# Experts' second layers as split passes by columns, in a two-layer decoder kernel

### What does this kernel compute?

```python
def _L1_ffn_ref(x, router_w, router_b, lang_w, lang_b, w1, b1, w2, b2):
    ...
    router_probs = jax.nn.softmax(router_logits, axis=-1)
    top_p, top_i = jax.lax.top_k(router_probs, TOP_K)          # 2 of 8
    top_p = top_p / top_p.sum(axis=-1, keepdims=True)
    h = jax.nn.gelu(jnp.einsum('bsd,edh->bseh', x, w1) + b1, approximate=False)   # d 128, h 512
    expert_out = jnp.einsum('bseh,ehd->bsed', h, w2) + b2
    sel = jnp.take_along_axis(expert_out, top_i[..., None], axis=2)
    return (top_p[..., None] * sel).sum(axis=2)
...
x = x + _L1_ffn_ref(_layernorm(x, axis=-1), L1_ffn_router_w, ...)
```

### What was edited?

Experts 4 to 7 of the first batch and all eight of the second have their second layer computed by columns: GpSimd splits the weights in two halves, ScalarE and VectorE split the gelu's output, and TensorE makes three 512-column passes per chunk with features on the output's partitions. VectorE multiplies the sum by the gate, which now has to lie along the columns: the transposed gates go to DRAM and come back broadcast to all partitions. GpSimd sums the units of a batch; TensorE turns the sum (all units but the last) and the last unit back into rows, and VectorE adds them to x. In the feed-forward stage the turns of batch 1 (F) and of batch 0 (for D) come one chunk later, and an expert's weight split and a bias row move. The last projection of D moves behind the first hidden passes of M. Buffers of the attention stages are laid into one arena and reused, and some semaphores are merged.

```diff
 F_ITEMS = [
-    ("x_add", "X", 1), ("stats", "F", 1), ("chunk", 3), ("hat", "F", 1), ("chunk", 4), ("turnx", "F", 1),
-    ("chunk", 5), ("split", "F", 1), ("F_gate", 1), *chunks(6, 10), ("F_split", 1, 0), ("chunk", 10),
-    ("F_split", 1, 1), ("chunk", 11), ("F_out", 0), ("chunk", 12), ("stats", "D", 0), ("chunk", 13), ("hat", "D", 0),
-    ("chunk", 14), ("turnx", "D", 0), ("chunk", 15), ("split", "D", 0), ("chunk", 16), ("keys", "D", 0),
+    ("x_add", "X", 1), ("stats", "F", 1), ("chunk", 3), ("hat", "F", 1), ("chunk", 4), ("chunk", 5),
+    ("turnx", "F", 1), ("chunk", 6), ("split", "F", 1), ("F_gate", 1), *chunks(7, 10), ("F_split", 1, 0),
+    *chunks(10, 12), ("F_out", 0), ("stats", "D", 0), *chunks(12, 14), ("hat", "D", 0), ("F_split", 1, 1),
+    ("chunk", 14), ("turnx", "D", 0), ("chunk", 15), ("F_bias", 1), ("split", "D", 0), ("chunk", 16), ("keys", "D", 0),
...
-M_LATE = {2 * i: items for i, items in enumerate(late_chain(1), 1)}
-M_ITEMS = [("x_add", "D", 1), *late_d[15]]
+M_CHAIN_ITEMS = late_chain(1)
+M_LATE = {2 * i: items for i, items in enumerate(M_CHAIN_ITEMS[1:], 1)}
+Y_OUT = {NE * NM - 2: [("y_out", 0, 0)], NE * NM: [("y_out", 0, 1)], B * NE * NM - 4: [("y_out", 1, 0)]}
+W2_AT = [2, 4, 6, 8, 12, 14, 16, 18]
+M_ITEMS = [("x_add", "D", 1), *M_CHAIN_ITEMS[0], *late_d[15]]
 for n in M_PAIRS:
-    M_ITEMS += [("pair", n), *(late_d[16] if n == 2 else []), *M_LATE.get(n, [])]
+    M_ITEMS += [("pair", n), *(late_d[16] if n == 2 else []), *M_LATE.get(n, []), *Y_OUT.get(n, [])]
...
+        U0 = 4
+        M_ROWS = U0 * NM
+        W2_ORDER = [*range(U0, NE), *range(U0)]
...
+            def store(b):
+                sp.dma_start(t["out"][b].rearrange("(n p) d -> p n d", p=P), x[b][:]).then_inc(stored, 16)
+
             for b in range(B):
-                sp.wait_ge(y_added, NE * (b + 1))
-                sp.dma_start(t["out"][b].rearrange("(n p) d -> p n d", p=P), x[b][:]).then_inc(stored, 16)
+                sp.wait_ge(m_gT, b + 1)
+                sp.dma_start(t["g_rows"][b], gT[b][:]).then_inc(g_out, 16)
+                sp.wait_ge(g_out, 16 * (b + 1))
+                for u in range(max(NE * b, U0), NE * (b + 1)):
+                    i = u - U0
+                    if i >= 4:
+                        sp.wait_ge(y_added, u - 3)
+                    load(g_bc[i % 4][:], t["g_rows"][b][u % NE:u % NE + 1].to_broadcast((P, S)), g_ld[i % 4])
...
+            def w2_split(i):
+                e = W2_ORDER[i]
...
+                g.tensor_tensor(flat(w2_hi[e][:]), M_w2[:, e], const("ones", 1).to_broadcast((P, HID)),
+                                ALU.mult).then_inc(w2_hi_s, 1)
+                pool.wait_ge(w2_hi_s, i + 1)
+                g.tensor_tensor(flat(w2_lo[e][:]), M_w2[:, e], flat(w2_hi[e][:]), ALU.subtract).then_inc(w2_ready, 1)
...
+                pool.wait_ge(y_added, u + 1)
...
+                g.tensor_tensor(y_sum[:], y_sum[:], y_part[u % 2][:], ALU.add).then_inc(y_summed, 1)
...
             def m_gelu(n):
-                gelu(F_CHUNKS + n, bank[M_H[n % 2]], ACT.Gelu, M_b1[:, n % (NE * NM):n % (NE * NM) + 1])
...
+                a.activation(h_full[n % 4][:], bank[M_H[n % 2]], ACT.Gelu,
+                             bias=M_b1[:, n % (NE * NM):n % (NE * NM) + 1]).then_inc(h_gelu, 1)
+                if n >= M_ROWS and n % 2:
+                    act.wait_ge(h_gelu, F_CHUNKS + n + 1)
+                    act.wait_ge(y_mm, F_CHUNKS + n - 3)
+                    a.copy(h_hi[n % 4][:], h_full[n % 4][:]).then_inc(h_hi_act, 1)
...
+            def high_half(n):
...
+                v.tensor_copy(h_hi[n % 4][:], h_full[n % 4][:]).then_inc(h_hi_dve, 1)
+
+            def low_half(n):
...
+                v.tensor_tensor(h_lo[n % 4][:], h_full[n % 4][:], h_hi[n % 4][:], ALU.subtract).then_inc(h_lo_s, 1)
...
+            def columns_unit(u):
...
+                v.tensor_tensor(dst[:], bank[M_Y[u % 2]], g_bc[i % 4][:], ALU.mult).then_inc(y_added, 1)
...
+            def m_pair(n):
+                if n % NM == 0:
+                    unit(n // NM - 1)
+                for m in range(max(n + 2, M_ROWS), min(n + 4, M_CHUNKS)):
+                    halves(m)
+
+            def y_add(b, part):
+                dve.wait_ge(y_turned, 2 * b + part + 1)
...
+                v.tensor_tensor(x[b][:], tiled(bank[M_T[part]]), x[b][:], ALU.add).then_inc(x_added, 1)
...
             def m_output(n):
...
-                output(F_CHUNKS + n, M_w2[:, u % NE, (n % NM) * P:(n % NM + 1) * P], M_Y[u % 2], n % NM == 0,
-                       n % NM == NM - 1)
+                if u < U0:
+                    return output(F_CHUNKS + n, M_w2[:, e, m * P:(m + 1) * P], M_Y[u % 2], m == 0, m == NM - 1)
+                if m == 0:
+                    pe.wait_ge(w2_ready, W2_ORDER.index(e) + 1)
+                pe.wait_ge(h_hi_act if n % 2 else h_hi_dve, (n - M_ROWS) // 2 + 1)
+                mm(y, w2_hi[e][:, m, :], h_hi[i][:], m == 0, False)
+                mm(y, w2_lo[e][:, m, :], h_hi[i][:], False, False)
+                pe.wait_ge(h_lo_s, n - M_ROWS + 1)
+                mm(y, w2_hi[e][:, m, :], h_lo[i][:], False, m == NM - 1).then_inc(y_mm, 1)
+
+            def m_turn(b, part):
...
+                src = y_part[(NE * (b + 1) - 1) % 2] if part else y_sum
+                for i in range(NT):
+                    last = nc.tensor.transpose(tile_of(M_T[part], i), src[:, i * P:(i + 1) * P], ident)
+                last.then_inc(y_turned, 1)
...
-            project(2 * HEADS - 1)
+
             def m_pair(n):
 
                 for m in range(n + 2, min(n + 4, M_CHUNKS)):
                     m_hidden(m)
+                if n == 2:
+                    project(2 * HEADS - 1)
                 m_output(n)
                 m_output(n + 1)
...
             follow(do, M_ITEMS)
+            m_turn(1, 1)
```

More of the change, by code:

```diff
@@ L91 @@
     8: [("x_add", "X", 0)], 9: [("stats", "F", 0)], 10: [("hat", "F", 0)], 11: [("turnx", "F", 0)],
[L92 removed]
+    12: [("split", "F", 0), ("F_gate", 0)], 14: [("F_split", 0, 0)], 15: [("F_split", 0, 1), ("F_bias", 0)]}
 X_FILL = [[("hidden", 0)], [("hidden", 1)], [("chunk", 0)], [("chunk", 1)], [("chunk", 2)]]
 F_ITEMS = [
[L95 to L98 removed]
+    ("x_add", "X", 1), ("stats", "F", 1), ("chunk", 3), ("hat", "F", 1), ("chunk", 4), ("chunk", 5),
+    ("turnx", "F", 1), ("chunk", 6), ("split", "F", 1), ("F_gate", 1), *chunks(7, 10), ("F_split", 1, 0),
+    *chunks(10, 12), ("F_out", 0), ("stats", "D", 0), *chunks(12, 14), ("hat", "D", 0), ("F_split", 1, 1),
+    ("chunk", 14), ("turnx", "D", 0), ("chunk", 15), ("F_bias", 1), ("split", "D", 0), ("chunk", 16), ("keys", "D", 0),
     ("chunk", 17), ("values", 0), ("queries", 16), ("chunk", 18), ("chunk", 19), ("queries", 17), ("chunk", 20), ("chunk", 21),
@@ L145, in build @@
         VAL_AT = W_AT + 4 * KB2
-        sb("arena", [P, (VAL_AT + 4 * KB2) // 4])
+        PROB_AT = VAL_AT + 4 * KB2
+        Q_AT = PROB_AT + 2 * prob_bytes
+        KEY_AT = Q_AT + 6 * KB2
+        sb("arena", [P, (KEY_AT + 4 * SX * 4) // 4])
         def at(name, shape, offset, dt=F32):
@@ L209, in build @@
         X_r0, X_bias = sb("X_r0", [P, H]), sb("X_bias", [P, P])
-        k_hi, k_lo = ([sb(f"k_{n}{b}", [P, SX], F32R) for b in range(B)] for n in ("hi", "lo"))
+        k_hi, k_lo = ([at(f"k_{n}{b}", [P, SX], KEY_AT + (2 * b + k) * SX * 4, F32R) for b in range(B)]
+                      for k, n in enumerate(("hi", "lo")))
         c_tok, c_hi, c_lo = sb("c_tok", [C, B, P]), sb("c_hi", [C, B, P], F32R), sb("c_lo", [C, B, P], F32R)
@@ L215, in build @@
         w_hi, w_lo = ([sb(f"w_{n}{p}", [P, P], F32R) for p in range(2)] for n in ("hi", "lo"))
-        q_hi, q_lo = ([sb(f"q_{n}{p}", [P, S], F32R) for p in range(2)] for n in ("hi", "lo"))
-        q_full = [sb(f"q_full{p}", [P, S]) for p in range(2)]
-        probs = [sb(f"probs{p}", [P, NT, SX]) for p in range(2)]
+        q_full = [at(f"q_full{p}", [P, S], Q_AT + p * KB2) for p in range(2)]
+        q_hi, q_lo = ([at(f"q_{n}{p}", [P, S], Q_AT + (2 + 2 * p + k) * KB2, F32R) for p in range(2)]
+                      for k, n in enumerate(("hi", "lo")))
+        probs = [at(f"probs{p}", [P, NT, SX], PROB_AT + p * prob_bytes) for p in range(2)]
         pT_hi, pT_lo = ([at(f"pT_{n}{k}", [P, S], PT_AT + (2 * k + m) * KB2, F32R) for k in range(NT + 1)]
@@ L232, in build @@
             for k, n in enumerate(("w1_hi", "w1_lo")))
+        free_slots = [PT_AT + i * KB2 for i in (1, 3, 5, 7, 8, 9)] + [VAL_AT + KB2, VAL_AT + 3 * KB2]
+        w2_hi = [at(f"w2_hi{e}", [P, NM, P], free_slots[e], F32R) for e in range(NE)]
+        w2_lo = [at(f"w2_lo{e}", [P, NM, P], XW_AT + e * KB2, F32R) for e in range(NE)]
+        h_hi = [at(f"h_hi{i}", [P, S], Q_AT + i * KB2, F32R) for i in range(4)]
+        h_lo = [at(f"h_lo{i}", [P, S], KEY_AT + i * SX * 4, F32R) for i in range(4)]
+        g_bc = [at(f"g_bc{i}", [P, S], PROB_AT + i * KB2) for i in range(4)]
+        y_sum = at("y_sum", [P, S], PROB_AT + prob_bytes)
```

(203 more changed lines are left out.)

6 lines of the change are left out of this document (3 added, 3 removed).

### What did one profiled run look like?

How to read it: one execution, slowest core, us unless ns; L and a number is a source line. 1 busy time by engine, 2 the same in 40 slices (tenths; PEclk the granted TensorE clock), 3 DMA queues, 4 the chain that set the end, 5 groups by cost and what they waited for, 6 DMA issues and landing times.

```text
span 510.6 us, 8998 instructions
## 1 busy us (share of the span) xinstructions
PE 487.3 (95%) x3156; PEld 416.5 (82%) x3156; DVE 309.5 (61%) x877; ACT 282.0 (55%) x599; POOL 158.2 (31%) x226
## 2 busy tenths in 40 slices
PE   3999999999999999998899999999999999999997
PEld 2787888889888888787787787777767788999996
DVE  5367878777688787733536767686788323652111
ACT  1346676765566766556346555556455347474442
POOL 4225333433533436511532534445351010100000
PEclk9999999999999999999999999999999999999999
DMA  8900000000000021002600000000000000000000
GB/s 217 311 25 1 1 2 1 1 2 1 0 1 2 2 61 33 0 2 75 185 1 1 21 22 23 0 22 22 21 1 2 1 1 1 1 0 22 1 1 22
DMA packets 17586, 14.18 MB, mean 28 GB/s; under 512 B 2915, under 2 KB 14469, under 8 KB 17541
## 3 DMA queue, kind: packets, MB, share of 16 engines
q1 hardware_dynamic: 17541, 13.60, 9.8%
HBM read 13.07 MB, written 0.52 MB: 27 GB/s over the span
## 4 chain that ended last, share of the span: by engine, by line
PE 76%; DVE 12%; ACT 6%; issue 3%; POOL 2%; DMA 1%; DVEq 0%; ACTq 0%; POOLq 0%
PE psum L1334 66%; PE psum L1520 6%; DVE pT_lo L1119 3%; PE psum L1566 3%; DVE neg_max L1096 2%; ACT pT_hi L774 2%; PE psum L1345 1%; DVE xhat L880 1%; ACT h_full L646 1%; DVE bn L869 1%; ACT probs L765 1%; DVE x L1064 1%; POOL rstd L448 1%; DMA x<-x_dram 1%; ACT L646 1%
## 5 line engine op out<-in xcount | busy, mean ns | idle before, releaser
L765 ACT ACTIVATE probs<-psum,neg_max 128x592 f32<-128x592 f32 (+4 forms) x128 | 82.2, 643 | 84.6 <-DVE neg_max L1096 84.4
L1096 DVE TENSOR_REDUCE neg_max<-psum 128x1 f32<-128x592 f32 (+4 forms) x128 | 80.0, 627 | 39.3 <-PE psum L1334 38.0
L492 POOL TENSOR_SCALAR probs<-probs,rdenom 128x589 f32<-128x589 f32 x64 | 49.0, 765 | 93.3 <-DVE rdenom L1113 93.3
L1334 PE MATMUL psum<-k_hi,q_hi 128*128 128x296 f32 (+1 forms) x192 | 70.5, 367 | 2.2 <-ACT probs L765 1.9
L1119 DVE TENSOR_TENSOR pT_lo<-psum,pT_hi 128x512 fp32r<-128x512 f32 (+1 forms) x80 | 53.1, 681 | 25.9 <-ACT pT_hi L774 25.6
L646 ACT ACTIVATE h_full<-psum,M_b 128x512 f32<-128x512 f32 x64 | 43.7, 688 | 45.3 <-PE psum L1334 44.6
L1334 PEld LDWEIGHTS psum<-M_w,h_full 128*128 128x128 f32 x512 | 62.1, 192 | 2.7
L1334 PE MATMUL psum<-M_w,h_full 128*128 128x128 f32 x512 | 62.3, 275 | 0.0
L1334 PE MATMUL psum<-k_hi,q_lo 128*128 128x296 f32 (+1 forms) x192 | 58.6, 305 | 0.0
L1334 PE MATMUL psum<-k_lo,q_hi 128*128 128x296 f32 (+1 forms) x192 | 58.6, 305 | 0.0
L1334 PE MATMUL psum<-z_hi,w_hi 128*128 128x512 f32 x120 | 55.9, 466 | 0.9 <-ACT h_full L646 0.8
(11 more groups left out here) (240 smaller groups left out, 930.5 us busy)
## 6 DMA issues: line engine op xcount, KB each, us to landing
M_w<-M_w_dram SPq DMA_DIRECT2D x8, 256.0 KB, 2.8
F_W1e<-F_W1e_dram SPq DMA_DIRECT2D x4, 256.0 KB, 2.8
F_W2e<-F_W2e_dram SPq DMA_DIRECT2D x4, 256.0 KB, 3.1
x<-x_dram SPq DMA_DIRECT2D x2, 256.0 KB, 3.1
X_WqT<-X_WqT_dram SPq DMA_DIRECT2D x1, 512.0 KB, 7.5
X_WkT<-X_WkvT_dram SPq DMA_DIRECT2D x1, 512.0 KB, 8.8
X_WvT<-X_WkvT_dram SPq DMA_DIRECT2D x1, 512.0 KB, 5.6
X_Wo<-X_Wo_dram SPq DMA_DIRECT2D x1, 512.0 KB, 6.8
```

The source lines that it names most:

```text
L492: g.tensor_scalar(probs[hd.p][:, i, 0:S + C], probs[hd.p][:, i, 0:S + C], rdenom[:, hd.p, i:i + 1], 1.0, ALU.mult, ALU.mult).then_inc(prob ...
L765: a.activation(dst, src, ACT.Exp, bias=neg_max[:, hd.p, i:i + 1], accum_out=sums[:, hd.p, i:i + 1]).then_inc(exp_done, 1)
L1096: v.tensor_reduce(neg_max[:, hd.p, i:i + 1], scores, axes, ALU.max, negate=True).then_inc(max_ready, 1)
L1334: return nc.tensor.matmul(out, lhsT, rhs, start=start, stop=stop, skip_group_check=True)
```

### What were the times without the change?

| | |
|---|---|
| median of 3 runs | 511.12 us (511.1 to 512.3) |
| profiled execution, its own time | 512.39 us |
| its span | 510.6 us |
| TensorE (PE) busy | 487.3 us, 95% |
| VectorE (DVE) busy | 309.5 us, 61% |
| ScalarE (ACT) busy | 282.0 us, 55% |
| GpSimd (POOL) busy | 158.2 us, 31% |
| granted TensorE clock | 1.0 of full speed |

### Did it help?

The edit hardly moved the run time (+0.26%).

The kernel took 513.5 us (median; 511.1 to 515.87) against 512.18 us for the kernel before in the same comparison: ratio 1.0026, 95% interval 1.0014 to 1.0038. It is a quarter of a per cent slower. The forecast was 506.7 us, with a range up to 511.5, so the time lies 2 us outside.

What follows compares the result with a forecast made beforehand. The prediction took TensorE's own instructions to bound the experts' stage at the kernel's end. Its terms, -9 - 2.5 - 0.5 + 1.6 + 1 + 5, gave -4.4 us, or 506.7 us, range 501.5 to 511.5.

Steps and rivals of the forecast that it cites:

- Fewer passes: Experts' stage: six more 512-column passes replace sixteen fp32 records in 24 of 32 pairs; 9 us less counted.
- Turns one chunk later in the feed-forward stage: Feed-forward stage: one more chunk of work ahead covers most of TensorE's 1.47 and 1.77 us waits; 2.5 us less.
- The last projection behind hidden passes: The last head's projection now has hidden passes ahead of it; about 0.5 us less.
- Four groups of transposes: Added on the path: four groups of four transposes at about 0.4 us each; 1.6 us more.
- Longer tail: After the last pass, product, transposes and add follow one after another in place of four row operations; 1 us more.
- Late chain of the second batch against VectorE and ScalarE: Pairs 14 to 34: about 11 us of VectorE and four table loads; part stops TensorE, 5 us more.
- the price of VectorE's work: Experts' stage, per pair: two low halves, one high half, half a gating product; about 2.3 of 2.8 us on VectorE.
- The forecast's way to the other side: VectorE sets the pace of all 24 pairs at 3.1 us, taking back 7 us: 513.5 us; slower given 0.11.

### Why was the prediction wrong?

The change made the kernel slower by a ratio of 1.0026 (1.0014 to 1.0038) where 4.4 us less were forecast. The main cause is one that the forecast put at nothing: GpSimd's splits of the second-layer weights collide with VectorE operations that TensorE waits for. With the same splits moved to other moments, and nothing else changed, the kernel took 506.26 us, 7.2 us less than the change as made.

Point by point:

- Fewer passes (forecast 9 us less): right. In the experts' stage M a pair of chunks took 2.77 us where TensorE waited for nothing, against 3.18 us before; 0.40 us times 24 pairs is 9.7 us.
- Turns one chunk later in the feed-forward stage (2.5 us less): right. TensorE's waits of 1.47 and 1.77 us became none and 0.40 us, and M's first passes began 2.95 us earlier.
- The last projection behind hidden passes (0.5 us less): right. TensorE's wait of 0.68 us for its input is gone.
- Four groups of transposes (1.6 us more): nearly right. Three of them hold TensorE for 0.36 to 0.41 us each, 1.2 us in all; the fourth lies in the tail, and the forecast counted it in both places.
- Longer tail (1 us more): right. From TensorE's last pass ahead of the tail to the end of the span it was 510.6 - 506.8 = 3.8 us before and 512.3 - 507.55 = 4.75 us after.
- Late chain of the second batch against VectorE and ScalarE (5 us more): nearly right for what it meant. With the splits moved, TensorE's waits in that part are 0.28, 0.30, 0.43, 0.89, 0.95 and 1.23 us, 4.1 us in all, where the kernel before has one of 0.18 us. By the starts of passes, which also count what a long record hides, the stops cost about 6 us, as an estimate: nine pairs there took 458.55 - 423.88 = 34.67 us against 459.02 - 427.49 = 31.53 us before, though fewer passes save 3.6 us of it and the two groups of transposes in it add only 0.8 us.
- With these sizes the forecast's own terms come to -9.7 - 2.95 - 0.7 + 1.2 + 0.95 + 5.9 = -5.3 us. The kernel with the splits moved is 511.84 - 506.26 = 5.6 us below the kernel before: the sum was sound, but for what it lacked (of its terms, the 5.9 us are read from that kernel).
- The step that failed is the price of VectorE's work, "about 2.3 us of a pair of 2.8 us", and with it the 5 us for its stops of TensorE. It was summed from durations measured while GpSimd stood idle, and the sixteen operations of 1.0 to 1.6 us that the change gives to GpSimd for the splits were left out, though they are in the diff. Four normalisations that take 1.1 us took 4.7 us beside the splits, and a cast of 0.42 us took 1.48 us. TensorE stood still for 2.63 and 2.90 us. The first of these stops is not even in the pairs for which the forecast saw danger: it lies ahead of a turn in a pair that is still computed by rows.
- Behind each standstill the granted clock fell to 0.5, the level of 1.2 GHz, in passes that are 0.43 us apart instead of 0.23. With TensorE kept busy through both waits, by ten and eleven passes more, the clock stayed up and the kernel took 511.65 us, so the clock's part is 1.5 to 1.9 us. By the profiled executions the collisions together cost 7.0 us: 5.2 us of idle time more than with the splits moved, and 1.5 us for the clock, nearly all of it behind the first stop; the last 0.3 us are not told apart.

The forecast's way to the other side, VectorE setting the pace of all 24 pairs at 3.1 us, gave 513.5 us (its 7 us on top of 506.7 make 513.7). That is the very time measured, but by luck, since the mechanism is not there: the last 14 pairs ran at 2.77 us, although GpSimd's sums of the units stretched a cast to 1.5 us in six of them, and TensorE waited for none. The delays that cost time came ahead of a turn that TensorE waits for at once, and three in a row.

The Trainium skill, page "SBUF — State Buffer", section "Who interferes with whom", says that VectorE and GpSimd share one pair of SBUF ports, which one instruction holds for its whole length while the other engine waits. The Trainium skill says there, too, that VectorE's copies, casts and tensor-scalar operations can need the pair, when they run in a mode that uses both this pair and VectorE's own, and so do its operations with two SBUF inputs against a GpSimd operation that reads SBUF; a VectorE operation with at most one SBUF input, outside those modes, does not. The trace agrees: normalisations from SBUF to SBUF went from 1.1 to 4.7 us, the gated sums that read PSUM kept 1.11 us beside the same splits, and normalisations that read PSUM took 1.36 us with and without them.

### What carries over to other kernels?

When a change gives work to an idle engine, look up which operations of the others will run at that moment, and price those by rows in which both engines are busy; durations from rows in which the helper stood idle did not hold here. Moving the helper's work out of the way was worth 7.2 us and cost nothing that the runs show. About 4 us of that came from a single semaphore wait, which held the first split back by 1.30 us, until four short operations on the critical path were done. Short VectorE operations suffered most: four of them together took as long as four GpSimd operations, 4.73 us in place of 1.1 us, while a longer one of 0.69 us took 1.50 us.

### What did the runs show of the hardware?

- VectorE and GpSimd hold each other up when both work in SBUF. VectorE's normalisations went from 1.1 to 4.73 us, its cast from 0.42 to 1.48 us, its two-input operation from 0.69 to 1.50 us. GpSimd kept its 1.04 and 1.26 us beside the normalisations, but beside the cast and the two-input operations its rounding took 1.48 us instead of 1.04 us.
- VectorE operations that read PSUM kept their length beside the same splits: 1.11 us for four gated sums, 1.36 us for four normalisations.
- A standstill of TensorE of 2.63 us was followed by a granted clock of 0.59 and 0.55 in the next stretches of 2 us, one of 2.90 us by 0.77, 0.50 and 0.87. With passes in the same places the mean granted clock was 0.999.
- The time that a lower clock costs is not what the table of clocks suggests: of 3.4 us of TensorE's speed lost, 1.5 to 1.9 us were in the end time. Behind the first stop 1.5 of 1.7 us were, behind the second 0.1 us, because there TensorE at full clock had to wait for VectorE instead.
